# A CIN and MLP tower in float32 on one core: x_four queued ahead of the tile loads, tile 0's layer 1 reordered, the tower's h1 kept in PSUM

## The chip, the core and the metric

One core of one Trainium2 chip. Times are device microseconds (us) of one launch, the median of several; lower is better. Engines: TensorE (PE, matmuls), VectorE (DVE), ScalarE (ACT), GpSimd (POOL), SyncE (SP, which issues most DMAs). Each runs its own instructions in order and waits on semaphores.

## The reference

For 1024 samples, 32 embedding rows of 32 numbers are gathered from 32 tables. Two layers of a compressed interaction network follow, then a small MLP:

```
e = stack([tbl_f[ids[:, f]] for f in range(32)], axis=1)      # (1024, 32, 32) = b, field, d
for W in (filter_0, filter_1):                                 # (32*32, 128), (32*128, 128)
    z = einsum('bhd,bmd->bhmd', e, prev)                       # prev = e at first
    prev = relu(einsum('bpd,pn->bnd', z.reshape(b, h * m, d), W))
z = concat(both layers, axis=1).sum(-1)                        # (1024, 256)
h = relu(concat([z, dense_ctx]) @ W_top1 + b_top1)             # 512
h = relu(h @ W_top2 + b_top2)                                  # 256
y = h @ W_top3                                                 # (1024, 1)
```

## The kernel before

**Tiles.** The work is cut into T = 64 tiles of 512 columns: 128 samples times 4 of the 32 values of d. Eight tiles (TPB) make a block of 128 samples. Precision is kept by splitting each matmul operand into a high part (fp32r) and a low part, the remainder; a product is three passes: high by high, high by low weights, low by high (lines 936 to 938, 953 to 955).

**One tile on PE** (`tile`, line 966) has 16 positions (`at`, 0 to 15). At each, two groups of three matmuls make layer 2 for eight fields: one into an a_bank (two of them), one into a d_bank (three). ACT scales the a_bank by the samples' own embedding values into `scaled` (line 540); DVE scales the d_bank, adds it and writes `mixed` (line 815); POOL sums `mixed` (line 407). PE may run two a_banks and three d_banks ahead. Between the positions stands layer 1 of the next tile (`L1_AT`: chunks at positions 4, 6, 9, 11; at 11 also the product of squares from `z_stack`, line 944). That makes 96 + 13 = 109 matmuls a tile. Layer 1 needs the products of each pair of fields: `base(t)` copies field rows into `x_bank` (ACT, line 474, position 13 two tiles earlier), DVE multiplies them by rolled copies of the rows (`products`, line 717), ACT takes the high part (line 480), DVE the low part (line 722). Chunk 0 of a tile is made at positions 13 to 15 two tiles ahead, the others at positions 0 to 8 one tile ahead.

**Where the rolled rows come from.** The embeddings of a block are transposed on PE in its predecessor's sixth tile (positions 8 and 11), copied to `x_t` by ACT (`turn_out`, line 450, positions 10 and 12) and written by SP to `x_rows` in DRAM (`write_x_rows`, line 318, eight DMAs, in the loop's step t % 8 == 0). From there SP loads:

- `load(t)`, five copies of 256 KB into `xb` for tile t (lines 334 and 336). It waits until tile t-1's low parts are there (position 8 of tile t-3); its users are `base(t)` at position 13 of tile t-2 and `products(t, k)`.
- `load_four(n)`, one copy of 256 KB into `x_four` (line 344): the rows of four tiles. ACT squares it at position 7 of tile 4n-2 (`square_four`, lines 489 and 493), DVE takes the low part (line 735).
- `stack(t)`, three copies of 64 KB from the squares to `z_stack` for tile t (line 353).

**The order of SP's queue** is written by hand (lines 356 to 379): `write_x_rows(0)`, `load_four(0)`, `load(2)`, `stack(1)`, then for each t from 3: `stack(t-1)`, for t % 8 == 0 `write_x_rows`, `load(t)`, and for t % 4 == 0 `load_four(t // 4)`. Tiles 0 and 1 take no load: their products are made from transposes of rolled rows (`spread_fields`, line 922).

**The head** on PE (lines 998 to 1018): transposes, `warm` (dummy matmuls, line 928) while the last gathers arrive, five `spread_fields` for tile 0, transposes, one for tile 1, five more warm matmuls, then layer 1 of tile 0 chunk by chunk, with the other four spreads between. The matmul over the squares comes last, then `layer1_out` (ACT, line 466) and `low_part` (DVE, line 740), and tile 0 begins. `square_four(0)` stands at position 3 of tile 0.

**The tower** (PE lines 1020 to 1062) goes over two halves of 512 samples. In each: four products of layer one (seven matmuls each, lines 1039 to 1045) and two of layer two (twelve each, line 1053), then the last product (line 1060). They rotate through four PSUM banks, `tower_bank[step % 4]`; `bank_of` waits until the step four earlier has left its bank. ACT writes relu(h1) twice, as high part to `h1h` (line 661) and whole to `h1` (line 662), which lies in the memory of `scaled`; DVE subtracts them to `h1l` (line 875). The features of the second half are folded after tile 63 by DVE, turned on PE (`turn_features(1)`, line 962) and split by ACT and DVE (lines 655, 603, 868).

Of the kernel before, what the change touches and what calls it, by code (L numbers as in the profile page):

```python
# [22 lines left out]
F32 = mybir.dt.float32  # L23
# [32 lines left out]
WARM_MATMULS = 10  # L56
# [17 lines left out]
def build_cin_tower(nc, dense_t, ids, tables, w0_pairs, w0_swapped, w0_last, w1, wt1, bt1, wt2, bt2, wt3, out):  # L74
    ctx = ExitStack()
    with ctx:
# [55 lines left out]
        h1 = scaled[:, :, :].rearrange(flat).rearrange("p (c b) -> p c b", b=B)  # L132
# [69 lines left out]
        loaded = [sem("loaded0"), sem("loaded1")]  # L202
# [91 lines left out]
        def loads_of(t):  # L294
            return 80 * (t // 2)

# [3 lines left out]
        def _(sp):  # L300
# [26 lines left out]
            def load(t):  # L327
# [6 lines left out]
                sp.dma_start(xb[:, par, 0, :], rolls(0, 4, 0, t)).then_inc(loaded[par], 16)  # L334
                for k in range(CHUNKS):
                    sp.dma_start(xb[:, par, k + 1, :], rolls(4 * k + 1, 4, 1, t)).then_inc(loaded[par], 16)  # L336
# [21 lines left out]
            load(2)  # L358
# [10 lines left out]
            stack(1)  # L369
            for t in range(3, T):  # L370
                stack(t - 1)
                if t % TPB == 0:
                    write_x_rows(t // TPB)
                load(t)
                if t % FOUR == 0:
                    load_four(t // FOUR)
                if t == WEIGHTS_WITH:
                    load_weights()
# [55 lines left out]
        def _(act):  # L434
# [33 lines left out]
            def base(t):  # L468

                act.wait_ge(loaded[t % 2], loads_of(t))  # L470
# [178 lines left out]
            act.wait_ge(d_added, PAIRS * T)  # L649
            step = 0  # L650
            for half in range(2):
                cols = slice(half * HALF_B, (half + 1) * HALF_B)
                if half == 1:
                    act.wait_ge(cols_folded, 2 * BT)
                    nc.scalar.activation(feat1h[:, cols], feat1_cols[:, cols], ACT.Copy).then_inc(feat_hi, 1)
                    features2_high(1)
                for c in range(H1 // P):
# [4 lines left out]
                    nc.scalar.activation(h1[:, c, cols], product, ACT.Relu,  # L662
                                         bias=bt1_sb[:, c:c + 1]).then_inc(tower_out, 1)
                act.wait_ge(pool_summed, pool_steps(T - 1, 3 * DG))
                for c in range(H2 // P):
# [3 lines left out]
                                         ACT.Relu, bias=bt2_sb[:, c:c + 1]).then_inc(tower_out, 1)  # L669
                step += 1  # L670
# [5 lines left out]
        def _(dve):  # L676
# [23 lines left out]
            def products(t, k):  # L700
# [5 lines left out]
                else:  # L706
                    dve.wait_ge(base_in_psum, t - 1)
                    one, other = x_bank[:, :], xb[:, t % 2, k + 1, :]
                    if k == CHUNKS - 1:
# [160 lines left out]
            def tower_low(half):  # L870

                cols = slice(half * HALF_B, (half + 1) * HALF_B)
                for c in range(H1 // P):
                    dve.wait_ge(tower_out, TOWER_STEPS * half + c + 1)
                    nc.vector.tensor_tensor(h1l[:, c, cols], h1[:, c, cols], h1h[:, c, cols].bitcast(F32),
                                            ALU.subtract).then_inc(h1_lo_ready, 1)
# [27 lines left out]
        def _(pe):  # L904
# [24 lines left out]

            def layer1(t, k):  # L930
# [8 lines left out]
                else:  # L939
                    if t == 0:  # L940
                        pe.wait_ge(stack_ready, 1)
                    else:
# [160 lines left out]
```

## Time and profile before

| | us |
|---|---|
| median of 3 runs | 1768.62 (1768.23 to 1770.21) |
| the profiled execution, its own time | 1771.57 |
| its span, first to last instruction | 1769.8 |
| mean granted TensorE clock | 0.981 of full |

The profile is of one execution, whose time lies 2.95 us over the median. Positions in it are us from the start of the span. "Busy" leaves out waits and the issuing of DMAs; "idle before, with a releaser" is the time an engine stood still before an instruction and what ended that. A tile on PE is counted here from its first matmul of line 953 to that of the next tile; tile 0 begins at 57.38, tile 6 at 211.79, tile 63 at 1708.87.

### The profile page before, as it was taken

The numbers are of one execution on the slowest core, as the hardware profiler recorded it, in microseconds if no ns is written. First come the engines' busy times: TensorE is split into PE (matmuls) and PEld (weight loads), VectorE is DVE, ScalarE is ACT, GpSimd is POOL, SyncE is SP. The second block draws the span as 40 slices with busy tenths as digits, with TensorE's granted clock in tenths as the row PEclk, the third lists the DMA queues.
The fourth block names the chain that finished last, engine by engine and source line by source line (L and its number), as shares of the span: only waits on it lengthen the run. The fifth ranks groups of instructions, "written<-read, shape, count | busy, mean of one in ns | idle before, by whom it ended". The sixth has DMA issues, their size and how long they took to land.

```text
span 1769.8 us, 29355 instructions
## 1 busy us (share of the span) xinstructions
PE 1658.2 (94%) x7215; PEld 1357.6 (77%) x7215; DVE 1546.3 (87%) x4890; ACT 1426.1 (81%) x4731; POOL 1476.1 (83%) x1158
## 2 busy tenths in 40 slices
PE   1999989998999979999799998999989998999998
PEld 0788868887788868888688886888778886888875
DVE  1799979998899969999699997999879997999995
ACT  3788868887888868888688887888778887888895
POOL 7699879998699968999699987999879995777873
PEclk9999989999899989999899999999989999999999
DMA  3312222222212222221212222221221221122100
GB/s 75 95 55 69 65 68 71 75 63 67 68 57 69 71 63 69 69 69 50 86 55 67 75 58 75 72 69 60 71 68 58 73 71 61 67 92 64 48 3 1
DMA packets 78136, 114.19 MB, mean 65 GB/s; under 512 B 11689, under 2 KB 28617, under 8 KB 77962
## 3 DMA queue, kind: packets, MB, share of 16 engines
q1 hardware_dynamic: 69770, 108.08, 18.3%
q0 software_dynamic: 8192, 4.21, 2.7%
q8 instruction: 57, 0.93, 0.2%
q14 instruction: 117, 0.96, 0.2%
HBM read 93.57 MB, written 6.30 MB: 56 GB/s over the span
## 4 chain that ended last, share of the span: by engine, by line
PE 83%; DMA 7%; SPq 3%; DVE 2%; issue 2%; POOL 2%; ACT 2%; ACTq 0%; DVEq 0%
PE a_bank L953 12%; PE a_bank L954 12%; PE a_bank L955 12%; PE d_bank L953 12%; PE d_bank L955 12%; PE d_bank L954 12%; DMA x_four<-x_rows 6%; PE l_bank L936 3%; PE l_bank L937 3%; PE l_bank L938 3%; SPq L336 2%; POOL landing L403 2%; DVE mixed L815 1%; PE l_bank L944 1%; ACT scaled L540 1%
## 5 line engine op out<-in xcount | busy, mean ns | idle before, releaser
L540 ACT ACTIVATE scaled<-a_bank,e_ring 128x128 f32<-128x128 f32 x4096 | 1175.9, 391 | 222.7 <-PE a_bank L955 216.3
L815 DVE SCALAR_TENSOR_TENSOR mixed<-d_bank,e_ring,scaled 128x128 f32<-128x128 f32 x4096 | 1130.2, 340 | 98.8 <-ACT scaled L540 71.1
L407 POOL TENSOR_TENSOR pair<-mixed 128x512 f32<-128x512 f32 x512 | 659.7, 1304 | 192.7 <-DVE mixed L815 178.2
L953 PE MATMUL a_bank<-w1h,p_hi 128*128 128x512 f32 x1024 | 407.8, 398 | 62.0 <-ACT scaled L540 60.9
L954 PE MATMUL a_bank<-w1l,p_hi 128*128 128x512 f32 x1024 | 403.1, 394 | 0.0
L953 PE MATMUL d_bank<-w1h,p_hi 128*128 128x512 f32 x1024 | 402.4, 393 | 0.6 <-DVE mixed L815 0.6
L955 PE MATMUL a_bank<-w1h,p_lo 128*128 128x512 f32 x1024 | 402.7, 393 | 0.0
L955 PE MATMUL d_bank<-w1h,p_lo 128*128 128x512 f32 x1024 | 401.7, 392 | 0.0
L954 PE MATMUL d_bank<-w1l,p_hi 128*128 128x512 f32 x1024 | 401.6, 392 | 0.0
L407 POOL TENSOR_TENSOR a_sum<-pair 128x512 f32<-128x512 f32 x256 | 332.3, 1298 | 20.1
L403 POOL DMA_INDIRECT landing<-in_tbl,ids_all x256 | 245.5, 959 | 47.0 <-issue 14.5
L953 PEld LDWEIGHTS a_bank<-w1h,p_hi 128*128 128x128 f32 x1024 | 194.3, 190 | 111.3 <-ACT scaled L540 69.0
L953 PEld LDWEIGHTS d_bank<-w1h,p_hi 128*128 128x128 f32 x1024 | 194.4, 190 | 42.3 <-DVE mixed L815 1.1
L955 PEld LDWEIGHTS a_bank<-w1h,p_lo 128*128 128x128 f32 x1024 | 194.5, 190 | 41.4
L954 PEld LDWEIGHTS d_bank<-w1l,p_hi 128*128 128x128 f32 x1024 | 194.3, 190 | 41.1
L955 PEld LDWEIGHTS d_bank<-w1h,p_lo 128*128 128x128 f32 x1024 | 193.9, 189 | 40.9
L954 PEld LDWEIGHTS a_bank<-w1l,p_hi 128*128 128x128 f32 x1024 | 194.8, 190 | 38.6
L407 POOL TENSOR_TENSOR a_sum<-a_sum 128x1024 f32<-128x1024 f32 x64 | 154.5, 2414 | 1.9
L717 DVE TENSOR_TENSOR z_bank<-x_bank,xb 128x512 f32<-128x512 f32 x186 | 127.7, 687 | 0.0
L722 DVE TENSOR_TENSOR z_lo<-z_bank,z_hi 128x512 fp32r<-128x512 f32 x186 | 126.0, 678 | 0.0
L480 ACT ACTIVATE z_hi<-z_bank 128x512 fp32r<-128x512 f32 x186 | 116.8, 628 | 0.1
L936 PE MATMUL l_bank<-z_hi,w0h 128*128 128x512 f32 x256 | 100.5, 392 | 0.0
(185 smaller groups left out, 1129.2 us busy)
## 6 DMA issues: line engine op xcount, KB each, us to landing
xb<-x_rows SPq DMA_DIRECT2D x310, 256.0 KB
z_stack<-sq_hi SPq DMA_DIRECT2D x126, 64.0 KB, 4.8
landing<-in_tbl,ids_all POOLq DMA_INDIRECT x256, 4.7
x_rows<-x_t SPq DMA_DIRECT2D x32, 128.0 KB, 2.2
x_four<-x_rows SPq DMA_DIRECT2D x16, 256.0 KB
z_stack<-sq_lo SPq DMA_DIRECT2D x63, 64.0 KB, 2.7
x_rows<-x_t SPq DMA_DIRECT2D x32, 64.0 KB, 2.1
landing<-in_wt SPq DMA_DIRECT2D x1, 512.0 KB, 6.7
```

Of the source, the lines that this page charges most:

```text
L403: nc.gpsimd.indirect_dma_start(landing[b % 2][:, f, :], None, tables[f], bass.IndirectOffsetOnAxis(ap=ids_all[:, b, f:f + 1], axis=0)).the ...
L407: nc.gpsimd.tensor_tensor(out_, in0, in1, ALU.add).then_inc(pool_summed, 1)
L480: nc.scalar.activation(z_hi[:, k, :], product_place(t, k), ACT.Copy).then_inc(z_hi_ready, 1)
L540: last = nc.scalar.activation(scaled[:, at % (2 * HALF), h * N:(h + 1) * N], a_bank[a_no(t, at)][:, h, :], ACT.Copy, scale=e_ring[:, t % ( ...
L717: nc.vector.tensor_tensor(product_place(t, k), one, other, ALU.mult).then_inc(z_ready, 1)
L722: nc.vector.tensor_tensor(z_lo[:, k, :], product_place(t, k), z_hi[:, k, :].bitcast(F32), ALU.subtract).then_inc(z_lo_ready, 1)
L815: last = nc.vector.scalar_tensor_tensor(out=mixed[:, slot, cols], in0=d_bank[d_no(t, at)][:, h, :], scalar=e_ring[:, t % (2 * TPB), field: ...
L936: nc.tensor.matmul(l1_bank[:, :], w0h[:, k, :], z_hi[:, k, :], start=k == 0, stop=False)
L937: nc.tensor.matmul(l1_bank[:, :], w0l[:, k, :], z_hi[:, k, :], start=False, stop=False)
L953: nc.tensor.matmul(o, p_hi[:, par, cols], hi, start=True, stop=False)
L954: nc.tensor.matmul(o, p_hi[:, par, cols], lo, start=False, stop=False)
L955: return nc.tensor.matmul(o, p_lo[:, par, cols], hi, start=False, stop=True)
```

## The change

Four things, in the order of the diff.

- SP's queue: `load_four` is issued ahead of `load(t)`, and `stack(1)` ahead of `load(2)`. The semaphore of a load is split in two: `loaded_base` for the first two copies, for which `base(t)` waits, and `loaded_rest` for the other three, for which `products(t, 1)` waits on DVE.
- The head: 13 warm matmuls instead of 10, and none later; `layer1_first` does the eight passes over high parts of tile 0's layer 1, then the four over low parts, then one spread, then the product of the squares. The three other spreads of tile 1 follow.
- The tower: ACT writes the whole relu back into its PSUM bank instead of `h1`, DVE reads it there, and `bank_of` waits for DVE's low part where the bank held h1. ACT no longer waits for all of `mixed` before the tower.
- The turn of the second half's features on PE, and ACT's high parts of them, go ahead of the first half's last product. That product waits for each of its two h2 parts by itself.

```
-WARM_MATMULS = 10
+WARM_MATMULS = 13
...
-        h1 = scaled[:, :, :].rearrange(flat).rearrange("p (c b) -> p c b", b=B)
...
-        loaded = [sem("loaded0"), sem("loaded1")]
+        loaded_base = [sem("loaded_base0"), sem("loaded_base1")]
+        loaded_rest = [sem("loaded_rest0"), sem("loaded_rest1")]
...
-                sp.dma_start(xb[:, par, 0, :], rolls(0, 4, 0, t)).then_inc(loaded[par], 16)
-                for k in range(CHUNKS):
-                    sp.dma_start(xb[:, par, k + 1, :], rolls(4 * k + 1, 4, 1, t)).then_inc(loaded[par], 16)
+                sp.dma_start(xb[:, par, 0, :], rolls(0, 4, 0, t)).then_inc(loaded_base[par], 16)
+                sp.dma_start(xb[:, par, 1, :], rolls(1, 4, 1, t)).then_inc(loaded_base[par], 16)
+                for k in range(1, CHUNKS):
+                    sp.dma_start(xb[:, par, k + 1, :], rolls(4 * k + 1, 4, 1, t)).then_inc(loaded_rest[par], 16)
...
             load_four(0)
-            load(2)
...
             stack(1)
+            load(2)
             for t in range(3, T):
                 stack(t - 1)
                 if t % TPB == 0:
                     write_x_rows(t // TPB)
-                load(t)
                 if t % FOUR == 0:
                     load_four(t // FOUR)
+                load(t)
...
             def base(t):
 
-                act.wait_ge(loaded[t % 2], loads_of(t))
+                act.wait_ge(loaded_base[t % 2], 32 * (t // 2))
...
-            act.wait_ge(d_added, PAIRS * T)
             step = 0
             for half in range(2):
                 cols = slice(half * HALF_B, (half + 1) * HALF_B)
-                if half == 1:
-                    act.wait_ge(cols_folded, 2 * BT)
-                    nc.scalar.activation(feat1h[:, cols], feat1_cols[:, cols], ACT.Copy).then_inc(feat_hi, 1)
-                    features2_high(1)
                 for c in range(H1 // P):
                     step += 1
                     act.wait_ge(tower_done, step)
                     product = tower_bank[step % 4]
                     nc.scalar.activation(h1h[:, c, cols], product, ACT.Relu, bias=bt1_sb[:, c:c + 1])
-                    nc.scalar.activation(h1[:, c, cols], product, ACT.Relu,
+                    nc.scalar.activation(product, product, ACT.Relu,
                                          bias=bt1_sb[:, c:c + 1]).then_inc(tower_out, 1)
...
+                if half == 0:
+                    act.wait_ge(cols_folded, 2 * BT)
+                    nc.scalar.activation(feat1h[:, HALF_B:B], feat1_cols[:, HALF_B:B], ACT.Copy).then_inc(feat_hi, 1)
+                    features2_high(1)
                 step += 1
                 act.wait_ge(tower_done, step)
...
                     one, other = x_bank[:, :], xb[:, t % 2, k + 1, :]
+                    if k == 1:
+                        dve.wait_ge(loaded_rest[t % 2], 16 * (CHUNKS - 1) * (t // 2))
...
-                    nc.vector.tensor_tensor(h1l[:, c, cols], h1[:, c, cols], h1h[:, c, cols].bitcast(F32),
-                                            ALU.subtract).then_inc(h1_lo_ready, 1)
+                    nc.vector.tensor_tensor(h1l[:, c, cols], tower_bank[(TOWER_STEPS * half + c + 1) % 4],
+                                            h1h[:, c, cols].bitcast(F32), ALU.subtract).then_inc(h1_lo_ready, 1)
...
+            def layer1_first():
+
+                for k in range(CHUNKS):
+                    pe.wait_ge(z_hi_ready, k + 1)
+                    nc.tensor.matmul(l1_bank[:, :], w0h[:, k, :], z_hi[:, k, :], start=k == 0, stop=False)
+                    nc.tensor.matmul(l1_bank[:, :], w0l[:, k, :], z_hi[:, k, :], start=False, stop=False)
+                for k in range(CHUNKS):
+                    pe.wait_ge(z_lo_ready, k + 1)
+                    nc.tensor.matmul(l1_bank[:, :], w0h[:, k, :], z_lo[:, k, :], start=False, stop=False)
+                spread_fields(1, 1, spread_bank[1][0])
+                pe.wait_ge(stack_ready, 1)
+                nc.tensor.matmul(l1_bank[:, :], w0_stack[:, :], z_stack[:, 0, :], start=False,
+                                 stop=True).then_inc(l1_done, 1)
...
             spread_fields(1, 0, z_bank[:, :])
-            warm(WARM_MATMULS // 2)
             pe.wait_ge(w0_ready, 1)
-            layer1(0, 0)
-            for k in range(CHUNKS):
-                layer1(0, k + 1)
+            layer1_first()
+            for k in range(1, CHUNKS):
                 spread_fields(1, k + 1, spread_bank[1][k])
...
             def bank_of(step, rows):
 
-                wait(pe, tower_out, step - 4)
+                done, of_h1 = divmod(step - 5, TOWER_STEPS)
+                if step > 4 and of_h1 < H1 // P:
+                    pe.wait_ge(h1_lo_ready, done * (H1 // P) + of_h1 + 1)
+                else:
+                    wait(pe, tower_out, step - 4)
...
                 before = step
-                if half == 1:
-                    turn_features(1)
...
-                pe.wait_ge(tower_out, before + H1 // P + H2 // P)
+                if half == 0:
+                    turn_features(1)
                 step += 1
                 o = bank_of(step, 1)
                 for k in range(H2 // P):
+                    pe.wait_ge(tower_out, before + H1 // P + k + 1)
```

## Rows read from the trace of the kernel before

**Rows 1.** The page: busy time of each engine; costliest groups, mean ns of one.

```profile
PE 1658.2 (94%) x7215; PEld 1357.6 (77%) x7215; DVE 1546.3 (87%) x4890; ACT 1426.1 (81%) x4731; POOL 1476.1 (83%) x1158
...
L722 DVE TENSOR_TENSOR z_lo<-z_bank,z_hi 128x512 fp32r<-128x512 f32 x186 | 126.0, 678 | 0.0
```

**Rows 2.** Windows (length, busy PE PEld DVE ACT POOL, clock, DMA): tile 6, seven together, 0, 7-12.

```profile
211.78:247.25 35.47, 27.21 (x110) 21.99 (x110) 24.27 (x78) 24.06 (x79) 22.99 (x19) 0.86 0.28 86
...
sum 252.39, PE 191.61 PEld 154.88 DVE 170.03 ACT 168.47 POOL 157.31; mean PE 27.37 PEld 22.13 DVE 24.29 ACT 24.07 POOL 22.47
...
57.37:86.91 29.54, 27.02 (x109) 21.54 (x110) 22.64 (x70) 22.76 (x73) 18.97 (x17) 0.94 0.37 108
247.25:395.65 148.40, 148.40 (x655) 122.84 (x654) 141.92 (x456) 127.32 (x433) 136.94 (x108) 1.00 0.21 66
```

**Rows 3.** Waits on the tile x_four: whole span.

```profile
  DMA x_four<-x_rows: 65.9, 8
```

**Rows 4.** Timeline of tile 6 (start, length, instruction, idle before it).

```profile
214.51 0.59 SPq L334 DMA_DIRECT2D xb<-x_rows  x1
...
219.62 2.44 SPq L344 DMA_DIRECT2D x_four<-x_rows  x1
...
233.73 0.60 ACT L489 ACTIVATE z_bank<-x_four 128x512 f32<-128x512 f32 x1 [8.93 <-DMA x_four<-x_rows]
...
235.96 0.80 PE L953 MATMUL a_bank<-w1h,p_hi 128*128 128x512 f32 x1 [8.26 <-ACT scaled L540]
```

**Rows 5.** Timeline of tile 30, the tightest.

```profile
848.68 0.59 SPq L334 DMA_DIRECT2D xb<-x_rows  x1
...
868.43 0.60 ACT L489 ACTIVATE z_bank<-x_four 128x512 f32<-128x512 f32 x1 [11.16 <-DMA x_four<-x_rows]
```

**Rows 6.** DMA queue of SP: packets, MB, share; from 214.5 to 219.8, then to 233.8.

```profile
q1 hardware_dynamic: 135, 0.27, 15.1%
...
q1 hardware_dynamic: 792, 1.57, 21.6%
```

**Rows 7.** Timeline of the head and of tile 0.

```profile
39.73 4.64 PE L928 MATMUL l_bank<-w1h 128*128 128x512 f32 x10 [6.24 <-ACT xb L615]
...
46.16 1.06 PE L922 MATMUL a_bank<-ident,xb 128*128 128x128 f32 x4
...
49.84 0.60 PE L922 MATMUL z_bank<-ident,mixed 128*128 128x128 f32 x4
...
52.16 0.58 ACT L450 ACTIVATE x_t<-d_bank 128x512 f32<-128x512 f32 x1
...
52.78 0.68 DVE L728 TENSOR_TENSOR z_stack<-x_bank,z_stack 32x512 fp32r<-32x512 f32 x1
...
58.50 0.69 SPq L344 DMA_DIRECT2D x_four<-x_rows  x1
...
64.22 0.60 ACT L489 ACTIVATE z_bank<-x_four 128x512 f32<-128x512 f32 x1 [0.44 <-DMA x_four<-x_rows]
...
66.84 1.06 SPq L353 DMA_DIRECT2D z_stack<-sq_hi  x1
...
79.51 0.50 PE L944 MATMUL l_bank<-z_stack,w_stack 96*128 96x512 f32 x1 [2.51 <-DMA z_stack<-sq_hi]
```

**Rows 8.** Timeline of the tower: ACT, DVE, POOL and PE rows.

```profile
1735.80 0.69 ACT L661 ACTIVATE w1h<-z_bank,bt_sb 128x512 fp32r<-128x512 f32 x1 [2.17 <-DVE mixed L815]
...
1738.25 5.72 DVE L875 TENSOR_TENSOR w1l<-scaled,w1h 128x512 fp32r<-128x512 f32 x3 [0.46 <-ACT scaled L662]
...
1741.81 1.61 POOL L407 TENSOR_TENSOR a_part<-a_sum 128x512 f32<-128x512 f32 x1
...
1748.57 1.88 PE L1060 MATMUL a_bank<-mixed,wt_sb 128*1 128x512 f32 x4 [0.78 <-ACT mixed L668]
...
1752.36 0.51 PE L1042 MATMUL a_bank<-z_hi,wt1h 128*128 128x512 f32 x1 [1.10 <-DVE z_hi L868]
...
1755.37 0.69 DVE L875 TENSOR_TENSOR w1l<-scaled,w1h 128x512 fp32r<-128x512 f32 x1 [2.46 <-ACT scaled L662]
```

More of the change, by code:

```diff
@@ L292, in kept @@
             return len(KEEP_AT) * t // TPB + 1
-        def loads_of(t):
-            return 80 * (t // 2)
         block = ctx.enter_context(nc.Block())
@@ L939, in layer1 @@
                 else:
-                    if t == 0:
-                        pe.wait_ge(stack_ready, 1)
-                    else:
-                        pe.wait_ge(stacked[t % 2], 48 * ((t + 1) // 2))
+                    pe.wait_ge(stacked[t % 2], 48 * ((t + 1) // 2))
                     nc.tensor.matmul(l1_bank[:, :], w0_stack[:, :], z_stack[:, t % 2, :], start=False,
```

## The prediction

> **What bounds the kernel now.** The page comes first: TensorE (PE) is busy 94% of the span, VectorE (DVE) 87%, ScalarE (ACT) 81%, GpSimd (POOL) 83% [rows 1]. A share says little while tiles differ, so the windows come next. Tiles 7 to 12, six in a row, take 148.40 us with PE busy in all of it at the full clock, 2.4 GHz: 24.73 us a tile, bound by PE alone. Seven others, the seventh tile of each group of eight (6, 14, up to 54), take 252.39 us together, 36.06 each. Tile 0 takes 29.54 [rows 2]. The waits on x_four name the stall: ACT stood idle 65.9 us in all for this load [rows 3].
>
> In the timeline of tile 6 SP, behind its eight writes to x_rows, issues all five copies of load(8) from 214.51, and the single copy into x_four only at 219.62. ACT squares x_four at 233.73 after 8.93 us idle, so it was ready at 224.80. PE ran out of free banks for 8.26 us and started at 235.96 with a matmul of 0.80 us, on the half clock, 1.2 GHz [rows 4]; the mean clock of this tile is 0.86, of the quiet ones 1.00 [rows 2]. Each such tile loses its idle time and then some us at 1.2 GHz.
>
> **Part 1, x_four ahead of load(t).** load_four waits for the writes to x_rows and for squares made four tiles ago; both are there when load(8) starts now, so x_four is issued at 214.5. The packets show when it lands. By 219.8, 5.3 us after the issue, the queue has moved 0.27 MB, one copy of 0.26 MB; by 233.8 it has moved 1.57 MB, all six [rows 6]. Tile 0 has the wanted order already: x_four is issued at 58.50 ahead of load(2), and ACT takes it at 64.22, 5.7 us later, with loads behind it [rows 7]. I take 5.7: x_four is there at 220.2 where ACT asks at 224.8. The tightest of the seven is tile 30: load(32) is issued at 848.68, ACT is ready at 857.27 (868.43 less 11.16 idle) [rows 5]; 8.6 us against 5.7. All seven stalls go: 252.39 - 7 x 24.73 = 79.3 us.
>
> What is late next? load(8) moves back by one copy, 2.8 us (1.3 MB in the 14 us after the first copy [rows 6]). The six copies still end near 233.5; base(8), which now asks only for the first two (near 226), stands at position 13, which without the stall comes at about 235. The wait for the other three stands on DVE in tile 7, after 236.5. The stall was also cover for work: in tile 6 DVE is busy 24.27 us, ACT 24.06 and POOL 22.99, against 24.73 for PE [rows 2]. ACT has 0.7 us to spare over 16 positions and two a_banks; its additions (two squares, four keeps) bunch at positions 7 to 10. Bounds: nothing, or 2 us a tile; I take 0.2, since the total fits, 1.3 in all. **Part 1: -78.** In the groups of four between, x_four is not waited for: nothing. The split of the load semaphore adds one wait a tile on DVE, with the work on mixed queued behind it; a load is issued over a tile ahead of it, so nothing there either.
>
> **Part 2, tile 0 and its head.** stack(1) goes ahead of load(2). Today it is issued at 66.84 behind it, and PE waits 2.51 us for z_stack at 79.51 [rows 7]; tile 0's mean clock of 0.94 is 1.8 us more [rows 2]. With nothing ahead in the queue its 0.2 MB lands before 71; the need is at 76. That is -4.3. The price: load(2) waits for the low squares and starts near 67.6 instead of 59.3. Two copies land by 76, and base(2) asks at about 80; the rest land by 84.5, where DVE, 3.6 us into tile 1, asks at about 85.5. A thin margin: price 0 to 2, taken 0.
>
> The head: ten warm matmuls from 39.73 take 4.64 us; three more add 1.3 and reach over the start of the first spread, 0.2 late at worst. If the clock is then up, a group of four transposes costs 0.60 as at 49.84, not 1.06 as at 46.16 [rows 7], and DVE's pace of products takes over: the last of them 0.7 earlier. The five later warm matmuls go, the high-part passes stand in their place, and three spreads no longer stand between passes. Then DVE bounds layer 1: its last low part (52.78, 0.68) ends 0.7 earlier, at 52.8 [rows 7]; one pass 0.5, high part 0.6 and low part 0.7 put tile 0 at 54.7, not 57.38. But x_four does not follow. Its chain is the turn out at 52.16, eight writes and the copy issued at 58.50; it moves with ACT's chain, by 0.7. ACT waited 0.44 for it already [rows 7]; now it waits 2.4. So the head gives 0.7, with 0 and 2.6 as ends, and the wait opens a hole of 2 us in PE that may cost clock again (up to 1.8). **Part 2: -5.0**, ends -2.5 and -7.
>
> The Trainium skill speaks against this part: by TensorE: Matmul & The Clock Gate, Part 4, a PE-mode transpose does not count as busy for the clock gate, so the passes behind the spreads, with no warm matmuls ahead, would find 1.2 GHz. Here the trace disagrees: in a run of nothing but transposes the group falls from 1.06 to 0.60 [rows 7]. By the rule the sum would be 2 us worse.
>
> **Part 3, the tower.** Today ACT's first relu waits 2.17 us for DVE, since h1 lies in scaled; three low parts take 5.72 us, against 0.69 each in the second half, where POOL is still [rows 8]. With the relu in place in PSUM the wait goes. The in-place relu is unseen: between 0.60 (ACT into PSUM [rows 7]) and 0.69 (ACT out of it [rows 8]), no dearer than now. The low parts read PSUM, as z_lo does beside POOL at 0.68 [rows 1]. The last is due near 1741.7, not 1744.0, and the second layer ends 2.4 earlier, at 1745.4. Banks are now freed by DVE's low part rather than by ACT; the first is needed for the third group after it, 5 us later.
>
> turn_features(1) goes ahead of the last product, so its 1.88 us cover ACT's two copies and DVE's two low parts. Today 4.57 us pass from the end of the second layer (0.78 before 1748.57) to the passes at 1752.36 [rows 8]. The folds behind it are bound by POOL's last add, which ends at 1743.42 [rows 8], plus 1.9 for sum and folds: in time for 1745.4. Then 0.7 for ACT's h2 and 1.88 of product leave 2.6: -1.9. At the end the product's first half no longer waits for the second h2: -0.9. **Part 3: -5.2**, ends -2.5 (low parts still slow) and -6.5.
>
> **Sum.** 78 + 5.0 + 5.2 = 88.2 us off the profiled execution, which took 1771.57 us around a span of 1769.8: 1683.4. The median before is 1768.62, 2.95 lower; less 88.2 it is 1680.4. Part of the difference should be stalls of other length, which go, part the execution itself: I take 1682.
>
> **Rivals.** *A, remainders in the seven tiles.* ACT or DVE is late after position 8, or base(8) comes late. For it: 0.5 to 0.7 us of room. Against: POOL, DVE and ACT all fit, and quiet tiles run at 24.73 to the hundredth. Price 1 to 2 us a tile: 1688 to 1696. Chance 0.15.
>
> *B, the reordering does not reorder.* If copies in flight shared the DMA engines evenly, x_four would land with the last of them and the seven stalls stay: 1768.6 - 10.2, 1758. The landing in tile 0 speaks against it [rows 7]. Chance 0.04. By the Trainium skill, DMA: Bandwidth & Descriptors, Queues, rings and completion order, descriptors are consumed in ring order but completion need not be in order; the trace here shows the first copy complete first.
>
> *C, better.* x_four in tile 0 lands in 4 us, the head gives its 2.6, and the median moves by 91: 1676 to 1679. Chance 0.08.
>
> *D, slower than before: the clock.* Today PE rests 8 us in every 210. If load without rests made the chip hold 1.2 GHz, PE, which bounds every tile, loses half of each such us. It takes 176 us of half clock, a mean below 0.95, to eat 88 us; at 0.94 the time is 1789. The 148 us at 1.00 [rows 2] speak against it. Chance 0.02.
>
> The forecast has the other 0.71. It lies within 1678 to 1687, most of C above 1677, A within 1696. I take 1677 to 1694. A time within 0.2% (3.5 us, about what a measurement of this kernel can tell) needs most of the stalls and a failed Part 2 or 3: 0.01. Slower 0.02, faster 0.97.
>
> **What would show it.** Right: the seven tiles at 24.7 to 25, ACT's wait for x_four gone but for tile 0, PE's for z_stack gone, mean clock over 0.995, x_four issued right behind the last write. In tile 0 ACT waits some 2 us for x_four, and PE behind it. In the tower no low part over 0.8 us, and the passes on the second half's features within 0.3 us of the last product. Wrong: ACT waiting over 1 us for x_four at tile 6; DVE waiting for the last three copies; a clock below 0.98; low parts of 1.8 us.

## The result, and the profile of the changed kernel

The changed kernel took **1684.89 us** (median of four runs, 1683.34 to 1687.57) against 1768.72 for the kernel before in the same job: a ratio of 0.9526, with a 95% interval of 0.951 to 0.9543. The forecast of 1682 is 2.9 us below the median, inside its range of 1677 to 1694. The profiled execution took 1683.34 us around a span of 1681.5; against the profiled one of before (1771.57) that is -88.2 us, the very sum of the prediction, in part by luck, as is shown below. Between the medians it is -83.8. What may make this difference of 4.4 us is taken up below.

The page of the changed kernel, its span, the engines' busy time, the granted clock in its 40 slices, and the first product of the pairs:

```profile
span 1681.5 us, 29351 instructions
...
PE 1636.0 (97%) x7213; PEld 1342.6 (80%) x7213; DVE 1540.7 (92%) x4890; ACT 1428.0 (85%) x4731; POOL 1475.9 (88%) x1158
...
PEclk9999999999999999999999999999999999999999
...
L963 PE MATMUL a_bank<-w1h,p_hi 128*128 128x512 f32 x1024 | 402.6, 393 | 3.2 <-ACT scaled L538 2.9
```

PE is busy 97% where it was 94% [rows 1], with 22 us less busy time for two matmuls fewer, since none of the seven stalls drops it to 1.2 GHz any more. The idle time ahead of a pair's first product is 3.2 us in the whole span.

The windows of the changed kernel, first the seven tiles that used to stall (6, 14, up to 54) and their sum, then tile 0 and the six quiet tiles 7 to 12 (columns as in [rows 2]):

```profile
207.08:231.94 24.86, 24.86 (x110) 20.55 (x111) 24.02 (x78) 23.88 (x79) 22.02 (x18) 1.00 0.34 104
...
sum 173.96, PE 173.95 PEld 143.82 DVE 168.41 ACT 167.24 POOL 152.52; mean PE 24.85 PEld 20.55 DVE 24.06 ACT 23.89 POOL 21.79
...
54.27:82.19 27.92, 25.15 (x109) 20.46 (x110) 22.26 (x69) 22.54 (x73) 21.24 (x19) 1.00 0.32 90
231.94:380.34 148.40, 148.40 (x656) 122.78 (x655) 141.98 (x457) 127.67 (x433) 138.03 (x109) 1.00 0.23 69
```

The seven sum to 173.96 where [rows 2] had 252.39: 78.4 us, and each is 0.12 over a quiet tile (148.40 / 6 = 24.73), at a clock of 1.00. Tile 0 takes 27.92 at a clock of 1.00, where it took 29.54 at 0.94.

The timeline of the changed kernel around tile 6 shows why: SP's issues, then ACT's rows that read x_four. The answer to [rows 4]:

```profile
209.68 0.59 SPq L342 DMA_DIRECT2D x_four<-x_rows  x1
210.37 0.57 SPq L331 DMA_DIRECT2D xb<-x_rows  x1
...
219.98 0.62 ACT L487 ACTIVATE z_bank<-x_four 128x512 f32<-128x512 f32 x1
220.50 0.64 ACT L491 ACTIVATE sq_hi<-x_four 128x512 fp32r<-128x512 f32 x1
```

x_four is issued ahead of the load, and ACT's row at 219.98 has no bracket behind it, so it waited for nothing, nor did the square after it. ACT asks for the copy 10.3 us after its issue; before, it was ready 5.2 us after the issue (224.80 and 219.62 [rows 4]), with five other copies ahead in the queue.

The head and tile 0 of the changed kernel (PE, ACT and SP; the answer to [rows 7]):

```profile
45.34 0.66 PE L921 MATMUL x_bank<-ident,mixed 128*128 128x128 f32 x4 [0.46 <-ACT mixed L618]
45.84 0.60 PE L921 MATMUL a_bank<-ident,xb 128*128 128x128 f32 x4
...
48.37 0.47 PE L933 MATMUL l_bank<-z_hi,w0h 128*128 128x512 f32 x1
...
50.82 1.28 PE L937 MATMUL l_bank<-z_lo,w0h 128*128 128x512 f32 x4
...
54.27 0.47 PE L963 MATMUL a_bank<-w1h,p_hi 128*128 128x512 f32 x1
...
57.43 0.69 SPq L342 DMA_DIRECT2D x_four<-x_rows  x1
...
63.93 0.60 ACT L487 ACTIVATE z_bank<-x_four 128x512 f32<-128x512 f32 x1 [3.24 <-DMA x_four<-x_rows]
...
65.83 0.62 SPq L351 DMA_DIRECT2D z_stack<-sq_hi  x1
...
66.17 0.50 PE L963 MATMUL a_bank<-w1h,p_hi 128*128 128x512 f32 x1 [2.77 <-ACT scaled L538]
...
67.84 0.58 SPq L331 DMA_DIRECT2D xb<-x_rows  x1
```

The high-part passes stand right behind the spreads, tile 0 begins at 54.27 (57.38 before), and x_four is issued at 57.43. Then ACT waits 3.24 us for it, until 63.93, and PE stands 2.77 us at 66.17. That hole is PE's largest idle time from tile 0 on. stack(1) is issued at 65.83, load(2) behind it.

The tower of the changed kernel (ACT, DVE, POOL and PE; the answer to [rows 8]):

```profile
1649.98 0.40 PE L1049 MATMUL z_bank<-z_stack,wd_stack 96*128 96x512 f32 x1
...
1651.89 0.69 ACT L654 ACTIVATE w1h<-z_bank,bt_sb 128x512 fp32r<-128x512 f32 x1 [1.26 <-PE z_bank L1055]
1652.47 0.65 ACT L655 ACTIVATE z_bank<-z_bank,bt_sb 128x512 f32<-128x512 f32 x1
...
1653.16 0.69 DVE L874 TENSOR_TENSOR w1l<-z_bank,w1h 128x512 fp32r<-128x512 f32 x1 [0.44 <-ACT z_bank L655]
...
1658.01 0.69 DVE L874 TENSOR_TENSOR w1l<-a_bank,w1h 128x512 fp32r<-128x512 f32 x1 [0.94 <-ACT a_bank L655]
...
1658.00 1.30 POOL L405 TENSOR_TENSOR a_part<-a_sum 128x512 f32<-128x512 f32 x1
...
1662.37 0.60 PE L972 MATMUL l_bank<-ident,feat_rows 128*128 128x128 f32 x4
1662.90 1.88 PE L1072 MATMUL a_bank<-mixed,wt_sb 128*1 128x512 f32 x4
1664.71 0.50 PE L1049 MATMUL a_bank<-z_stack,wd_stack 96*128 96x512 f32 x1
```

The first relu waits for PE's product and no longer for DVE; each low part takes 0.69; the passes on the second half's features begin at 1664.71, as the last product of the first half (1662.90 and 1.88) ends. PE has no idle time in these 31.5 us; before, the same stretch took 36.8.

### The profile page after: what moved, and what is told of

It reads as the page before. It is cut to its first block, busy times and chain, and to the rows that moved or that the text cites. A ratio compares the mean times of both kernels' runs of the same rounds, so it can differ in the third digit from the quotient of the medians.

```text
span 1681.5 us, 29351 instructions
## 1 busy us (share of the span) xinstructions
PE 1636.0 (97%) x7213; PEld 1342.6 (80%) x7213; DVE 1540.7 (92%) x4890; ACT 1428.0 (85%) x4731; POOL 1475.9 (88%) x1158
## 4 chain that ended last, share of the span: by engine, by line
PE 95%; POOL 2%; DMA 1%; issue 1%; ACT 1%; DVE 0%; SPq 0%; ACTq 0%; DVEq 0%
PE a_bank L963 14%; PE d_bank L963 14%; PE a_bank L965 14%; PE a_bank L964 14%; PE d_bank L965 14%; PE d_bank L964 14%; PE l_bank L949 3%; PE l_bank L951 3%; PE l_bank L950 3%; POOL landing L401 2%; PE l_bank L954 1%; DMA x_four<-x_rows 0%; PE z_bank L1063 0%; ACT scaled L538 0%; SPq L315 0%
## 5 line engine op out<-in xcount | busy, mean ns | idle before, releaser
L963 PE MATMUL a_bank<-w1h,p_hi 128*128 128x512 f32 x1024 | 402.6, 393 | 3.2 <-ACT scaled L538 2.9
L964 PE MATMUL a_bank<-w1l,p_hi 128*128 128x512 f32 x1024 | 398.8, 389 | 0.0
```

What stands on the lines that cost most here:

```text
L963: nc.tensor.matmul(o, p_hi[:, par, cols], hi, start=True, stop=False)
L964: nc.tensor.matmul(o, p_hi[:, par, cols], lo, start=False, stop=False)
```

## The experiments

Twelve runs. Each was timed beside the kernel before; ratios have 95% intervals. Edits are against the kernel named.

**The change apart.** *only_four*, against before: x_four's copy moves ahead of the load, and nothing else.

```diff
-                load(t)
                 if t % FOUR == 0:
                     load_four(t // FOUR)
+                load(t)
```

> The kernel before with one edit: in SP's loop load_four(t // 4) is issued ahead of load(t); one load semaphore, old head, old tower. Theory (queue place): the seven stalls are the five copies ahead of x_four and nothing else, so this alone gives seven tiles of 24.8 to 25 us, ACT's wait for x_four only at tile 0 (0.4), and 1768.7 - 78.3 = 1690 us. Rival (the split of the load semaphore does part of it): base(8) now waits for all five copies that end at 233.5, where position 13 comes at 235, and ACT waits there instead; then some 2 to 5 us remain in each of the seven tiles and the time is 1705 to 1725.

Measured: 1695.25 us against 1769.62, ratio 0.9584 [0.9569, 0.9599]. One moved line carries 74 us; the time is 5 us above the theory's 1690. Its windows of tile 14, of tile 30 and the sum of the seven, ACT's late row in tile 30, and PE's row that opens tile 31:

```profile
408.23:433.47 25.24, 25.01 (x109) 20.38 (x110) 24.14 (x78) 23.78 (x79) 22.68 (x19) 1.00 0.34 102
807.16:833.16 26.00, 25.01 (x109) 20.38 (x110) 24.23 (x78) 23.79 (x79) 23.45 (x19) 1.00 0.35 100
...
sum 175.46, PE 174.24 PEld 143.41 DVE 168.69 ACT 167.04 POOL 154.00; mean PE 24.89 PEld 20.49 DVE 24.10 ACT 23.86 POOL 22.00
...
831.36 0.60 ACT L474 ACTIVATE x_bank<-xb 128x512 f32<-128x512 f32 x1 [1.24 <-DMA xb<-x_rows]
...
833.16 0.47 PE L953 MATMUL a_bank<-w1h,p_hi 128*128 128x512 f32 x1 [0.99 <-ACT scaled L540]
```

Five of the seven tiles are at 24.83 to 24.86, as in the changed kernel. In tile 30, where x_four and the load behind it are issued latest (4.55 us into the tile, 2.6 to 3.5 in the others), base(t) waits for all five copies (1.24 us at 831.36), PE stands 0.99 us at the tile's end, and it takes 26.00; tile 14 takes 25.24. x_four itself is waited for once more, 1.0 us in tile 0, where [rows 3] had 65.9 in all. So the split of the load's semaphore begins to pay only once those waits are gone. These two tiles are 1.6 us of the missing 5. Another 1.6 stand in the tower of this profile: it takes 38.3 us for 36.8, PE's clock being 0.50 from 1664.84 to 1668.25, behind two holes of 1.24 and 0.73 us that the tower of before also has, there at the full clock. The rest isn't placed.

*only_head*, against before: the new order in the head alone.

```diff
-WARM_MATMULS = 10
+WARM_MATMULS = 13
...
-            warm(WARM_MATMULS // 2)
...
-            layer1(0, 0)
-            for k in range(CHUNKS):
-                layer1(0, k + 1)
+            layer1_first()
+            for k in range(1, CHUNKS):
```

> The kernel before with the head alone changed: 13 warm matmuls, none later, layer1_first. Theory: tile 0 begins near 54.3 instead of 57.4, but x_four is issued only 1 us earlier, ACT waits about 3 us for it at position 3, and tile 1 begins only 0.5 to 1 us earlier than at 86.9: 1768 us, within 0.1% of before. Rival (the head is worth its 3 us): tile 1 begins at 83.8 and the time is 1765.6.

Measured: 1769.61 against 1769.62, ratio 1.0001 [0.9992, 1.001]. Tile 0 begins at 54.28, 3.1 us earlier than in the profile of before, and gives most of it back: PE stands 3.52 us in it, for x_four, the mean clock of tile 0 is 0.89, and tile 1 begins at 85.65 for 86.92. The medians show no gain at all. The waits for x_four in the whole span are 68.5 us where they were 65.9.

*only_psum* and *only_tower*, against before. The first has the relu in place in PSUM, the low parts that read it, and the banks' wait for them; the second also moves turn_features(1) and its ACT copies, and waits for h2 piece by piece.

```diff
-                    nc.scalar.activation(h1[:, c, cols], product, ACT.Relu,
+                    nc.scalar.activation(product, product, ACT.Relu,
...
-                    nc.vector.tensor_tensor(h1l[:, c, cols], h1[:, c, cols], h1h[:, c, cols].bitcast(F32),
+                    nc.vector.tensor_tensor(h1l[:, c, cols], tower_bank[(TOWER_STEPS * half + c + 1) % 4],
...
(only_tower alone:)
-                if half == 1:
-                    turn_features(1)
...
+                if half == 0:
+                    turn_features(1)
```

> The kernel before with h1 kept in PSUM, the turn of the features and the last product where they were. Theory: the three low parts that took 5.72 us take 0.69 each, ACT's wait of 2.17 falls to about 1.2, the second layer of the first half ends 2.4 us earlier, nothing after it changes: 1768.7 - 2.4 = 1766.3 us. Rival (the low parts were not on the path, since the fold behind POOL's last add is): the second half's passes start no earlier, 0 to 0.5 us.

> The kernel before with both edits of the tower alone (h1 kept in PSUM, features turned ahead of the last product). Theory: from the first matmul of the tower to the end 31.5 us instead of 36.8, so 1768.7 - 5.3 = 1763.4 us. Rival (the gain of the tower needs the quieter end of the changed kernel): below 2 us.

Measured: only_psum 1768.03, ratio 0.9993 [0.9984, 1.0002]; only_tower 1764.57, ratio 0.9973 [0.9962, 0.9985]. In their profiles the stretch from the tower's first matmul to the end of the span takes 34.5 and 31.5 us, against 36.8 before and 31.5 in the changed kernel: -2.3 for the relu in PSUM, -3.0 for the order. PE's rows with idle time in only_psum's tower:

```profile
1743.54 1.88 PE L1062 MATMUL a_bank<-mixed,wt_sb 128*1 128x512 f32 x4 [0.78 <-ACT mixed L666]
...
1747.35 0.50 PE L1044 MATMUL a_bank<-z_hi,wt1h 128*128 128x512 f32 x1 [1.10 <-DVE z_hi L866]
...
1760.56 1.88 PE L1062 MATMUL x_bank<-mixed,wt_sb 128*1 128x512 f32 x4 [0.78 <-ACT mixed L666]
```

These three holes (0.78, 1.10, 0.78) are those of [rows 8] and the same one before the last product. Two more of before, 1.24 us at 1742.33 and 0.72 at 1744.02, where PE waited for DVE's low parts, are gone with the relu in PSUM; in only_tower's tower PE has none. The relu in PSUM by itself is under what the runs can tell (1.6 us by the medians, with an interval that holds 1), and stands on the profile.

**The split of the semaphore, the place of stack(1), and a dose.** *one_wait*, against the changed kernel: base(t) waits for all five copies again.

```diff
                 act.wait_ge(loaded_base[t % 2], 32 * (t // 2))
+                act.wait_ge(loaded_rest[t % 2], 16 * (CHUNKS - 1) * (t // 2))
```

> The changed kernel with one more wait: base(t) waits for all five copies of its load, as before the change. Theory (the split of the semaphore pays in tile 0 and where the writes to x_rows come late): ACT waits for xb about 4 us in tile 0, where base(2) comes at 80.1 and the last copy lands near 84.5, and 0.5 and 1.2 us in tiles 14 and 30; 1688 to 1690 us. Rival (the split is worth nothing, the copies are there anyway): 1685.

Measured: 1690.68 (1690.32 to 1692.12), ratio 0.9556 [0.9541, 0.9571], 5.8 us above the changed kernel. In its timeline ACT's base of tile 16 and PE's first product of tile 15 stand late:

```profile
84.55 0.60 ACT L473 ACTIVATE x_bank<-xb 128x512 f32<-128x512 f32 x1 [2.81 <-issue]
...
86.36 0.47 PE L964 MATMUL a_bank<-w1h,p_hi 128*128 128x512 f32 x1 [2.56 <-ACT scaled L539]
...
87.48 0.63 PE L965 MATMUL d_bank<-w1l,p_hi 128*128 128x512 f32 x1
...
436.52 0.60 ACT L473 ACTIVATE x_bank<-xb 128x512 f32<-128x512 f32 x1 [1.42 <-issue]
...
438.32 0.47 PE L964 MATMUL a_bank<-w1h,p_hi 128*128 128x512 f32 x1 [1.17 <-ACT scaled L539]
```

1.17 us of PE idle are in tile 14 (26.17 long), 0.77 in tile 22 (25.76), 0.25 in tile 30 (25.24). The most is earlier: at 84.55 ACT has waited 2.81 us to make the base of tile 2, PE 2.56 at 86.36, and tile 1 then runs partly at 1.2 GHz (matmuls of 0.63 from 87.48) and takes 26.47. Tiles 0 and 1 carry 6.0 of the 8.7 us between the two spans (1690.2 and 1681.5). Not all of that is the missing split: in this execution the hole of 2.68 us behind x_four in tile 0 was followed by half clock too (0.63 from 66.83), which by their mean clocks happened in most runs of the changed kernel as well (see changed_again below). By the medians the split is worth 5.8 us, once x_four is early and load(2) queues behind the low squares.

*stack_behind*, against the changed kernel: load(2) ahead of stack(1), as before the change.

```diff
-            stack(1)
             load(2)
+            stack(1)
```

> The changed kernel with stack(1) issued behind load(2) again. Theory: z_stack lands near 79, PE waits 2.5 to 3 us for it at 76.1 and the clock falls for some 3.4 us more: 1687.5 to 1689.5 us. Rival (x_four's late landing in tile 0 had moved PE so that z_stack is no longer awaited): 1685.

Measured: 1686.47 (1685.88 to 1686.84), ratio 0.9533 [0.9518, 0.9548], 1.6 us above the changed kernel and between the two expectations. PE's matmul waits 0.19 us for z_stack in its profile (its weight load 0.61), not 2.5; in that execution ACT waited 4.4 us for x_four and tile 0 took 31.03. The hole behind x_four moves PE's own need of z_stack: the matmul stands at 79.46 here, at 79.01 in changed_again below, whose hole is 3.67 us for 3.95. So the stack's lateness lay almost wholly under x_four's. The order of stack(1) is worth less than the 4.3 of the prediction; these runs don't part it from the clock in tile 0.

*two_ahead*, against the changed kernel: a dose. The first two copies of the load go ahead of x_four, the other three behind.

```diff
+                load_first(t)
                 if t % FOUR == 0:
                     load_four(t // FOUR)
-                load(t)
+                load_rest(t)
```

> The changed kernel with x_four issued behind the first two copies of its load instead of ahead of all five. Leaves the place in the queue as the only dose: two copies at 2.6 us each. Theory: x_four lands 5.7 + 5.2 = 10.9 us after the load's issue; ACT asks 10.3, 9.4, 9.1, 8.6, 10.4, 10.3, 10.4 us after it in the seven tiles, so it waits 0.6 to 2.3 us each, some 8 in all, of which PE's lead takes 0.7 each: 3 to 4 us over the changed kernel, 1688.5. Rival (copies in flight share the engines, x_four lands with the last): stalls of 8 us again, 1740 to 1765.

Measured: 1696.1, ratio 0.9585 [0.957, 0.9599], +11.2 us. ACT's wait for x_four in tile 22 and PE's behind it, and the window of that tile:

```profile
616.20 0.51 SPq L346 DMA_DIRECT2D x_four<-x_rows  x1
...
626.36 0.60 ACT L493 ACTIVATE z_bank<-x_four 128x512 f32<-128x512 f32 x1 [2.85 <-DMA x_four<-x_rows]
...
628.60 0.50 PE L969 MATMUL a_bank<-w1h,p_hi 128*128 128x512 f32 x1 [2.19 <-ACT scaled L544]
...
610.51:639.52 29.01, 26.82 (x110) 21.48 (x110) 24.27 (x78) 23.98 (x79) 23.05 (x19) 0.94 0.33 100
```

x_four is issued at 616.20 and taken at 626.36: 10.2 us with two copies ahead of it. The waits are 14.3 us in all over eight places, of which 3.9 are tile 0's, whose queue this edit leaves alone. Both expectations missed the time. The landing came about as the first one said; its cost did not: four of the seven tiles (25.2 to 25.4) hide nearly all of it, and three (27.1, 29.0, 27.2) take it with PE idle and, in tile 22, a clock of 0.94. It is far from the full stall, so x_four's landing follows its place in the queue, and rival B falls.

**What is left in tile 0.** *changed_again*: the changed kernel itself, five more timings.

> The changed kernel itself, for its spread and for a second profile. Theory (its runs differ by tile 0: the hole behind x_four is sometimes followed by half clock and varies with x_four's landing): median 1684 to 1686 us, runs 3 to 4 us apart; where the profile's time is over 1684, tile 0 is longer than 27.92 us by the same amount and all other tiles are as before to 0.1 us. Rival (the spread comes from somewhere else): tile 0 at 27.9 again and the surplus in other tiles or in the tower.

Measured: 1685.17 (1682.54 to 1686.59), ratio 0.9516 [0.9504, 0.9528]. Its profiled execution took 1685.76, 2.42 more than the first. SP's, ACT's and PE's rows in tile 0 of that execution:

```profile
59.16 0.69 SPq L342 DMA_DIRECT2D x_four<-x_rows  x1
...
64.84 0.60 ACT L487 ACTIVATE z_bank<-x_four 128x512 f32<-128x512 f32 x1 [4.14 <-DMA x_four<-x_rows]
...
67.07 0.50 PE L963 MATMUL a_bank<-w1h,p_hi 128*128 128x512 f32 x1 [3.67 <-ACT scaled L538]
...
68.58 0.63 PE L949 MATMUL l_bank<-z_hi,w0h 128*128 128x512 f32 x1
...
71.57 0.57 PE L964 MATMUL d_bank<-w1l,p_hi 128*128 128x512 f32 x1
71.97 0.40 PE L965 MATMUL d_bank<-w1h,p_lo 128*128 128x512 f32 x1
```

The hole is 3.67 us where it was 2.77. The copy itself was no slower (5.7 us from its issue, 6.5 in the first execution), but it was issued 1.7 us later (59.16 for 57.43), though the first write to x_rows was issued at 51.90 and 51.85: SP waits for those writes to land, and they took longer. Behind the hole the matmuls take 0.63 instead of 0.39 from 68.58 to 71.57: PE at 1.2 GHz. Tile 0 takes 30.39, 2.47 more than in the other execution, and the span is 2.5 longer (1684.0 for 1681.5). The difference between these two executions is this one hole and the clock behind it. Of the nine timed runs of the changed kernel the three with a mean clock of 1.0 took 1682.5 to 1683.4 us, the six others 1684.2 to 1687.6.

*squares_later*, against the changed kernel: in tile 0 ACT asks for x_four three positions later.

```diff
-SQUARES_TILE, SQUARES_AT, FIRST_SQUARES_AT = FOUR - 2, 7, 3
+SQUARES_TILE, SQUARES_AT, FIRST_SQUARES_AT = FOUR - 2, 7, 6
```

> The changed kernel with the first squares at position 6 instead of 3, SP's queue as in the changed kernel. Theory: ACT's wait and PE's hole of 2.8 us go, but load(2) still starts only behind stack(1), near 68, while its users now come 3 us earlier (base(2) at 77.3, DVE's second product at 83): ACT or DVE waits 1 to 3 us for it, of which PE feels 0 to 2: 1680 to 1682.5 us against 1680.2 with the split queue. Rival (the queue edit did nothing): 1680.2.

Measured: 1684.85 (1683.01 to 1685.16), ratio 0.9517 [0.9505, 0.9529]: nothing gained, against both expectations. In its profile x_four is no longer waited for and tile 0 takes 25.88, with 0.90 us idle at its end, but load(2), which queues behind the low squares, is late: ACT waits 1.16 us for its base, DVE stands 2.63 before the second product of the load, and tile 1 takes 26.94, with 1.79 idle. The wait went one transfer down the queue. This profile is of its fastest run (1683.01); the three slowest have a mean clock of 0.999, and no trace shows where it fell.

*squares_split*, against squares_later: load(2) cut in two, its first two copies ahead of stack(1), which its squares hold up, the other three behind.

```diff
+            load_first(2)
             stack(1)
-            load(2)
+            load_rest(2)
```

> The changed kernel, and after it: the first squares stand at position 6 of tile 0 instead of 3, and SP issues the first two copies of load(2) ahead of stack(1), the other three behind it. Theory (tile 0's remaining 3.2 us are ACT asking at position 3 for an x_four that lands at 63.9): no wait of ACT for x_four, no idle of 2.8 us on PE, tile 1 begins at 79.3 to 79.6 instead of 82.2, 2.8 us off: 1682 us where the changed kernel had 1684.9; and the runs lie closer, since no hole is left in which the clock can fall. Rival (x_four is only the first of several late transfers): PE waits for z_stack at position 11, or DVE for the other three copies in tile 1, and the gain is below 1 us.

Measured: **1680.16** (1680.0 to 1680.2), ratio 0.9497 [0.9484, 0.951]: 4.7 us better than the changed kernel, where 2.8 were expected, and its runs agree to 0.2 us where those of the changed kernel spread over 4. The gain over the expected one fits the clock that no hole costs any more. The windows of its tiles 0 and 1:

```profile
54.37:79.23 24.86, 24.86 (x110) 20.55 (x111) 22.70 (x69) 22.56 (x73) 22.00 (x20) 1.00 0.40 105
79.23:103.96 24.73, 24.73 (x111) 20.47 (x109) 23.39 (x77) 20.93 (x72) 22.30 (x18) 1.00 0.32 104
```

**The head by itself**, on this version, where nothing waits for x_four any more. *best_old_head*: ten and five warm matmuls and the old order of passes. *best_short_warm*: the new order with 10 warm matmuls instead of 13.

```diff
(best_old_head, against squares_split)
-WARM_MATMULS = 13
+WARM_MATMULS = 10
...
+            warm(WARM_MATMULS // 2)
...
-            layer1_first()
-            for k in range(1, CHUNKS):
+            layer1(0, 0)
+            for k in range(CHUNKS):
+                layer1(0, k + 1)
```

> squares_split with the head of the kernel before (10 warm matmuls, 5 more later, layer 1 of tile 0 chunk by chunk with the spreads between). Theory (the head is worth its 3 us once nothing behind it is late): tile 0 begins at 57.4 instead of 54.4 and everything follows: 1683.2 us. Rival (the chain of the writes to x_rows sets tile 0's pace in any case): tile 1 begins at the same 79.2, 1680.2 us.

> squares_split with 10 warm matmuls instead of 13, the passes of layer1_first kept. Theory: the transposes of the spreads run at 0.86 us a group of four again, DVE's last product is 0.8 us later and tile 0 begins 0.8 to 1.2 us later: 1681.2 us; the reordered passes give the other 2 us of the head. Rival (the clock is all of the head's gain): 1683.

Measured: best_old_head 1681.41, ratio 0.9499 [0.9487, 0.9511] (five of its six runs; the sixth took 5927 us and is left out); best_short_warm 1680.08 (1679.76 to 1681.12), ratio 0.9493 [0.948, 0.9505]. Both stand under their theories (1683.2 and 1681.2). The new head is worth 1.25 us against squares_split, which was timed in another job, and 1.3 against best_short_warm in the same one, where no run of the one reaches those of the other; the three more warm matmuls bring nothing that the medians show. PE's rows behind the ten warm matmuls in best_short_warm:

```profile
39.74 4.63 PE L933 MATMUL l_bank<-w1h 128*128 128x512 f32 x10 [6.24 <-ACT xb L619]
45.34 0.66 PE L927 MATMUL x_bank<-ident,mixed 128*128 128x128 f32 x4 [0.97 <-ACT mixed L624]
45.84 0.60 PE L927 MATMUL a_bank<-ident,xb 128*128 128x128 f32 x4
```

Ten warm matmuls in 4.63 us are at 1.2 GHz throughout, as the 4.64 of [rows 7] are; yet the first transposes here take 0.66 and 0.60, where they took 1.11 and 1.06 there until about 49. The same instructions found a different clock. Over the fourteen profiles the slow transposes followed ten warm matmuls in two of six, and thirteen in none of eight. Whether the three more prevent them is not shown by so few; if they do, they are worth their 1.4 us only in some executions.

## Why the prediction came out right, and where it was off

**Part 1 (-78): right.** Tile 1 begins 4.73 us earlier and the tower's first matmul 83.0 us earlier (1649.98 for 1732.98), so the tiles between give 78.3. The remainder of 0.12 us a tile was taken as 0.2. The reason is the one given, the order in SP's queue: only_four has it alone, and two_ahead, with half a megabyte put back ahead of x_four, brings part of the stall back. The sentence "so nothing there either", on the wait that the split adds on DVE, held: no instruction waits for a load into xb in the changed kernel. What was not priced is what the split saves, though this part used it when it let base(8) ask for two copies alone. one_wait puts it at 5.8 us, 6.0 of its profile's 8.7 in tiles 0 and 1 and the rest in tiles 14, 22 and 30. The late base in those three tiles is rival A's, in a kernel without the split.

**Part 2 (-5.0): the sum came out in the profile, but by luck.** Tile 1 begins at 82.19 for 86.92, -4.73. The price of 0 for load(2) held: base(2) stands at 80.13 in ACT without a wait. Four things were off.

First, x_four: "now it waits 2.4" became 3.24 and, in changed_again, 4.14, and the hole in PE of 2 us 2.77 and 3.67. ACT asked at 60.7 in both, 0.4 earlier than the 61.1 of the sum. In the first execution the rest is the copy (6.5 us from issue to ACT's start for "I take 5.7"); in the other it took 5.7, and the rest is its issue, at 59.16 and not 57.8, since the writes to x_rows landed later. The clock behind the hole held once and fell once, as "may cost clock again (up to 1.8)" allowed; in the profiles of only_head, one_wait, stack_behind and two_ahead, which have this hole too (2.68 to 3.95 us), it fell each time.

Second, "that is -4.3", for z_stack. It counts the old wait of 2.51 us and its clock in full, beside a new hole of 2 us that moves PE's need of z_stack back by as much. stack_behind is 1.6 us above the changed kernel, and its PE waits 0.19 us: this term was mis-sized.

Third, "the head gives 0.7, with 0 and 2.6 as ends". By itself it gave nothing (only_head), since the earlier tile 0 waits for the same x_four; freed of that wait, some 1.3.

Fourth, a part of the 4.73 is a poor head in the profile of before. There tile 0 began at 57.38, but in the profiles of only_four and only_psum, whose head is the old one, at 56.0 and 55.9, and tile 1 at 84.2 in both. Against these the changed kernel gains 2.0 us by tile 1 in its better profile and loses 0.5 in the other (84.70). The medians agree that little is left of Part 2 without the split: one_wait (1690.68) is 4.6 us below only_four (1695.25), and the tower alone gives 5.

**Part 3 (-5.2): right.** 36.8 us became 31.5, -5.3; only_tower alone the same. The low parts take 0.69 beside POOL, the in-place relu 0.65, in the bracket of 0.60 to 0.69, and PE's five holes are gone. One term went unnamed: POOL's own adds became faster too. The last took 1.61 [rows 8] and takes 1.30, once DVE reads one operand from PSUM. That fits what the Trainium skill says (SBUF — State Buffer, Who interferes with whom): a DVE instruction with two SBUF inputs contends with a GpSimd instruction that reads SBUF, one with a single SBUF input does not. The rows agree in both directions, 1.91 us a low part (5.72 for three) against 0.69, and 1.61 against 1.30.

**The step from profile to median: wrong.** Of the 2.95 us by which the profile of before lay above its median, the prediction gave about half to stalls that go, and took 1682. The 4.4 us between -88.2 and -83.8 are 2.85 by which that profile lies above the median of its four runs, and 1.55 by which the profile of the changed kernel lies below its own. Of the first, 1.4 fit the poor head. The second fits tile 0 at the full clock, which makes 2.5 us between the two profiles of the changed kernel. That the median runs differ from the profiled ones in just this is inferred from their clocks, not seen in traces, and 1.5 us stay open. The new kernel thus has a loss that its own profile did not show, and that Part 2 had named and set at nothing in the sum.

**The rivals.** A: not in these tiles, as above. B: refuted by only_four and two_ahead. (The bytes of [rows 6] alone could not refute it, since they don't tell which copy they belong to.) C: its premise of a landing in 4 us failed (6.5 and 5.7); squares_split reaches 1680.16 by taking the wait away instead. D: PEclk is 9 in all slices and the mean clock of the profiled execution 1.0, so the load without rests cost no clock.

The weighed rule, that transposes don't count as busy for the clock gate (TensorE: Matmul & The Clock Gate, Part 4, in the Trainium skill), finds no support here: in the changed kernel seven groups of transposes run at 0.66 to 0.60 from 45.34 and the passes behind them at 0.39 to 0.50, the full clock, if with thirteen warm matmuls ahead; the fall from 1.06 to 0.60 inside a run of transposes [rows 7] came in only_tower as well. Still open is why the same ten warm matmuls leave the first transposes at 1.06 in some executions (before, only_tower) and at 0.60 in others; the runs show that it is worth 1.3 to 1.5 us, but not what decides it.

## What to carry to other kernels

Order a DMA queue by when each transfer is needed, not by which tile it belongs to: x_four, which ACT asks for 10.3 us after its issue, stood behind a load whose first copies are asked for 19.5 us after theirs (229.87 and 210.37 at tile 6 of the changed kernel). That order cost 74 us, and the other costs no instruction. When a wait goes, ask at once what the next one in the same queue is, and split a semaphore that stands for pieces needed at different times: before the change no engine waited for a load into xb, and after it the split is worth 5.8 us. And price a change against several executions, since a profile of one may hold a poor start (1.4 us here) or hide a hole that costs the clock in others (2.5 us).

## What the runs showed of the hardware that was not expected

- The clock behind a hole: PE idle for 2.77 us in tile 0 was followed by matmuls at 0.39 us; idle for 3.67 us, by 3.4 us of matmuls at 0.63 that began 1.5 us after the hole had ended. The hole's length alone doesn't decide it: in one_wait 2.68 and 2.56 us idle (before 65.98 and 86.36) were followed by matmuls at 0.63, 0.9 and 1.1 us later. In only_four's tower matmuls at 0.63 stood right behind two holes of 1.24 and 0.73 us; the same two holes in before left them at 0.40.
- The clock in the head differs between executions of the same instructions: the group of four transposes takes 1.06 or 0.60 us behind ten warm matmuls.
- The low parts of the tower and POOL's adds slowed each other before: with one operand in PSUM the low part went from 1.91 to 0.69 us and POOL's last add from 1.61 to 1.30.
- A copy of 256 KB with only landed writes ahead of it in the queue was taken by a waiting ACT 5.7 us after its issue before the change, 6.5 in one execution of the changed kernel and 5.7 in the other.
- The eight writes to x_rows ahead of it land at different speeds: SP, which waits for them, issued x_four 5.6 us after the first of them in one execution of the changed kernel and 7.3 in the other, 5.7 before.
